# An order of its own for every engine at the end of a stage, with four chunks of the next stage's work made there

**Profile.** How to read it: one execution, slowest core, us unless ns; L and a number is a source line. 1 busy time by engine, 2 the same in 40 slices (tenths; PEclk the granted TensorE clock), 3 DMA queues, 4 the chain that set the end, 5 groups by cost and what they waited for, 6 DMA issues and landing times.

```text
span 727.3 us, 15461 instructions; the slowest of 8 cores (722.1 to 727.3 us)
## 1 busy us (share of the span) xinstructions
PE 683.8 (94%) x4149; PEld 542.3 (75%) x4149; DVE 577.6 (79%) x963; ACT 459.9 (63%) x1101; POOL 249.0 (34%) x324
## 2 busy tenths in 40 slices
PE   4599999999978999999979999999998999999996
PEld 3588888888856889989867888888875555555553
DVE  5989999999226777777744589989985899999974
ACT  2467667666615666666656877878775656565653
POOL 4010010010002545555523366766750233323232
PEclk9899999999968999999999999999999999999999
DMA  7994233332424555555313233232420578787887
GB/s 191 230 253 150 88 104 102 91 101 87 131 74 131 175 174 163 175 173 162 114 43 119 88 99 107 89 112 92 115 62 1 73 90 113 91 114 93 111 129 118
DMA packets 60722, 85.89 MB, mean 118 GB/s; under 512 B 5592, under 2 KB 24032, under 8 KB 60640
## 3 DMA queue, kind: packets, MB, share of 16 engines
q1 hardware_dynamic: 46896, 60.25, 27.4%
q0 software_dynamic: 13744, 24.67, 22.0%
HBM read 51.86 MB, written 40.89 MB: 128 GB/s over the span
## 4 chain that ended last, share of the span: by engine, by line
PE 85%; DVE 5%; issue 3%; DMA 3%; ACT 2%; DVEq 0%; SPq 0%; POOL 0%; ACTq 0%; POOLq 0%
PE bank L853 8%; PE bank L694 5%; PE bank L729 4%; PE bank L696 4%; PE bank L716 4%; PE bank L940 4%; PE bank L864 4%; PE bank L723 4%; PE bank L913 4%; PE bank L914 4%; PE bank L830 4%; PE bank L752 4%; PE bank L922 4%; PE bank L840 4%; PE bank L889 3%; PE bank L956 3%
## 5 line engine op out<-in xcount | busy, mean ns | idle before, releaser
L1558 DVE SCALAR_TENSOR_TENSOR ring<-plane_a,taps,ring 128x1024 f32<-128x1024 f32 x112 | 151.4, 1356 | 4.5
L1324 DVE SCALAR_TENSOR_TENSOR ring<-plane_a,taps,ring 128x1024 f32<-128x1024 f32 x105 | 132.8, 1277 | 6.6 <-PE bank L696 4.3
L1715 POOL TENSOR_TENSOR ring_r<-ring,ring_r 128x512 fp32r<-128x512 f32 x31 | 39.9, 1286 | 118.8 <-ACT ring_r L1065 118.8
L1694 POOL DMA_DIRECT2D ring_r<-in_patches x32 | 16.9, 534 | 148.3 <-PE bank L696 148.3
L1759 POOL DMA_DIRECT2D out<-ring x30 | 25.6, 855 | 117.6 <-DVE ring L1644 96.5
L853 PEld LDWEIGHTS bank<-ring,squares 128*128 128x128 f32 x256 | 48.1, 190 | 19.7 <-issue 14.1
L853 PE MATMUL bank<-ring,squares 128*128 128x260 f32 x256 | 61.4, 383 | 0.8 <-DVE ring L1539 0.8
L1539 DVE TENSOR_TENSOR ring<-ring,bank 128x260 f32<-128x260 f32 x128 | 45.8, 420 | 16.0 <-ACT ring L1145 13.5
L694 PE MATMUL bank<-ring,plane_a 128*128 128x128 f32 x256 | 57.6, 308 | 0.0
L1013 ACT ACTIVATE ring<-bank 128x128 f32<-128x128 f32 x128 | 33.7, 278 | 29.5 <-PE bank L696 29.5
L696 PE MATMUL bank<-squares,ring 128*128 128x128 f32 x256 | 50.9, 281 | 0.0
(11 more groups left out here) (206 smaller groups left out, 1872.8 us busy)
## 6 DMA issues: line engine op xcount, KB each, us to landing
out<-ring POOLq DMA_DIRECT2D x60, 256.0 KB, 5.0
ring<-x_scratch SPq DMA_DIRECT2D x34, 256.0 KB, 2.7
ring_r<-in_patches POOLq DMA_DIRECT2D x32, 256.0 KB, 3.1
q_scratch<-ring SPq DMA_DIRECT2D x32, 256.0 KB, 2.0
ring<-q_scratch SPq DMA_DIRECT2D x32, 256.0 KB, 3.3
ring<-in_x SPq DMA_DIRECT2D x32, 256.0 KB, 3.7
x_scratch<-ring SPq DMA_DIRECT2D x32, 256.0 KB, 2.2
out<-x_scratch SPq DMA_DIRECT2D x30, 256.0 KB, 3.4
```

Of the source, the lines that this page charges most:

```text
L1324: v.scalar_tensor_tensor(out=eight(parts(n)), in0=tap_rows(n, own[m]), scalar=taps0[:, own[m]:own[m] + 1], in1=eight(parts(n) if m else se ...
L1558: v.scalar_tensor_tensor(out=eight(convs_v(n)), in0=tap_rows(edge_pair(n), own[m]), scalar=taps1[:, own[m]:own[m] + 1], in1=eight(convs_v( ...
L1715: g.tensor_tensor(rounded(x1_low(t)), flat(x1_out(t)), rounded(x1_high(t)).bitcast(F32), ALU.subtract).then_inc(x1_low_done, 1)
```

**Timings so far.**

| what | before |
|---|---|
| median of 3 runs | 728.11 us |
| the profiled execution, its time | 728.86 us |
| its span, slowest core | 727.3 us |
| TensorE (PE) busy | 683.8 us, 94% of the span |
| VectorE (DVE) busy | 577.6 us, 79% |
| ScalarE (ACT) busy | 459.9 us, 63% |
| GpSimd (POOL) busy | 249.0 us, 34% |
| chain that ended last, by engine | PE 85%, DVE 5%, issue 3%, DMA 3%, ACT 2% |
| PE busy in 360 to 365, 365 to 370, 370 to 375 us | 3.74, 3.60, 3.59 us of 5 |
| PE busy in 405 to 420 us, each 5 us | 5.00 us of 5 |

**Task.**

```python
qkv = conv1x1(W_qkv, x)                       # x is x1 here; q_s, k_s, v_s its thirds
v_s_conv = depthwise_conv3x3(v_s, W_dw)
attn = softmax(einsum('bhcn,bhdn->bhcd', q, k) * scale_s)   # over all pixels
out_s = conv1x1(W_proj_s, einsum('bhcd,bhdn->bhcn', attn, v) + v_s_conv)
spatial_weights = conv1x1(W_ff2, gelu(conv1x1(W_ff1, x)))
out_f = conv1x1(W_proj_f, irfft2(rfft2(x) * rfft2(spatial_weights)))
return x + out_s * sigmoid(gate_f(out_s)) + out_f * sigmoid(gate_s(out_f))
```

**Modification.** From the second stage's last reading on, the round-wise lists of TensorE, ScalarE, VectorE and GpSimd end after round 30, and each engine goes on with a list written out call by call. Four chunks of v, those that the third stage made in its steps 4 to 7, are made in these lists (`make_held_v`): one from the chunk of x1 that still lies in the ring, three from x1 read back by `load_held`. ScalarE saves them in the ring (`save_held_v`), and the SyncE queue copies them to the frame by DMA once the columns have freed it (`copy_held`). The last but one product of ff1 and the last one of ff2 go to other banks. In the third stage `make_v` and `save_v` skip the four chunks, and the copies of x1 to the output for these no longer wait for a v.

```diff
+        held_chunks = (3, 4, 5, 2)
+        def held_v(n): return {3: 24, 4: 26, 5: 25, 2: 27}[n]
+        def held_x1(n): return {3: x1_out(STEPS - 3), 4: 27, 5: 28, 2: 29}[n]
+        def held_bank(n): return {3: 1, 4: 0, 5: 1, 2: 3}[n]
...
+        def ff1_bank(t): return 3 if t == STEPS - 2 else 5
+        def spatial_bank(t): return 2 if t == STEPS - 1 else 6
+        def v_number(t): return t if t < 2 else t - len(held_chunks)
+        def made_later(t): return t not in held_chunks
...
+            def load_held(t):
+                if t == STEPS - 4:
+                    for i in range(3):
+                        moved(sp, x1_stored, STEPS - 6 + i)
+                        done(sp, read_made, STEPS - 3 + i)
+                        sp.dma_start(flat(held_x1(held_chunks[1 + i])), x1_d[chunk_of(STEPS - 6 + i)]).then_inc(held_loaded[i], 16)
+            skewed([(4, store_x1), (0, after(4, load_chunk)), (4, load_held)])
...
+            sp.wait_ge(held_made, len(held_chunks))
             def load_x1(t):
-                done(sp, v_made, t, 2)
-                sp.dma_start(flat(x1_in(t)), x1_d[edge(t)]).then_inc(x1_loaded[t % 4], 16)
+                if made_later(t):
+                    done(sp, v_made, v_number(t), 2)
+                    sp.dma_start(flat(x1_in(t)), x1_d[edge(t)]).then_inc(x1_loaded[v_number(t) % 4], 16)
                 if t < STEPS - 2:
                     sp.dma_start(image_rows(out, edge(t)), x1_d[edge(t)]).then_inc(out_seeded[t % 4], 16)
-            skewed([(0, load_x1)])
+            def copy_held(t):
+                if t == 7:
+                    for n in sorted(held_chunks):
+                        done(sp, cols_made, n + 2)
+                        sp.wait_ge(held_saved, len(held_chunks))
+                        sp.dma_start(rows_of(inner_a, edge(n)), four(flat(held_v(n)))).then_inc(held_copied[n - 2], 16)
+            skewed([(0, load_x1), (0, copy_held)])
...
             def make_ff1(t):
                 x1_low_made(pe, t)
-                done(pe, gelu_done, t, 1)
-                mm_split(bank[:, 5, :], (high("ff1"), low("ff1")), (rounded(x1_high(t)), rounded(x1_low(t)))
+                if t < STEPS - 2:
+                    done(pe, gelu_done, t, 1)
+                elif t == STEPS - 2:
+                    done(pe, x1_done, t + 1)
+                else:
+                    done(pe, gelu_done, t, 2)
+                mm_split(bank[:, ff1_bank(t), :], (high("ff1"), low("ff1")), (rounded(x1_high(t)), rounded(x1_low(t)))
                          ).then_inc(ff1_made, 1)
             def add_gram(t):
...
             def make_s(t):
                 done(pe, gelu_done, t)
-                s_pair_read(pe, t - 1)
+                if t < STEPS - 1:
+                    s_pair_read(pe, t - 1)
+                else:
+                    all_done(pe, projected)
+                    done(pe, out_low_done, t)
                 for k in range(4):
                     to = in_place(t, k)
-                    last = mm(bank[:, 6, to * 128:(to + 1) * 128], flat(gelu(t))[:, k * 128:(k + 1) * 128],
+                    last = mm(bank[:, spatial_bank(t), to * 128:(to + 1) * 128], flat(gelu(t))[:, k * 128:(k + 1) * 128],
                               weight("ff2"), start=True, stop=True)
                 last.then_inc(s_made, 1)
-            def add_gram_early(t):
-
-                if t < STEPS - 2:
-                    add_gram(t)
-
-            def add_gram_late(t):
-
-                if t >= STEPS - 2:
-                    add_gram(t)
-
-            skewed([(0, read_out), (1, turn_out), (2, project), (3, turn_x1), (4, make_ff1), (5, add_gram_early), (5, make_s),
-                    (5, add_gram_late)])
+            def make_held_v(n):
+                i = held_chunks.index(n)
+                if n == 3:
+                    done(pe, x1_done, STEPS - 3)
+                else:
+                    pe.wait_ge(held_loaded[i - 1], held_moved)
+                if n == 2:
+                    done(pe, gelu_done, STEPS - 2)
+                else:
+                    done(pe, divided, STEPS - 1)
+                    at_least(pe, held_saved, i - 1)
+                mm(bank[:, held_bank(n), :], weight("v1"), flat(held_x1(n)), start=True, stop=True).then_inc(held_made, 1)
+            skewed([(0, read_out), (1, turn_out), (2, project), (3, turn_x1), (4, make_ff1), (5, add_gram), (5, make_s)],
+                   rounds=STEPS - 1)
+            read_out(31)
+            add_gram(26)
+            project(29)
+            turn_x1(28)
+            turn_out(30)
+            make_s(26)
+            make_ff1(27)
+            add_gram(27)
+            turn_x1(29)
+            make_held_v(3)
+            make_s(27)
+            turn_out(31)
+            project(30)
+            make_ff1(28)
+            add_gram(28)
+            make_held_v(4)
+            make_s(28)
+            project(31)
+            make_ff1(29)
+            turn_x1(30)
+            make_ff1(30)
+            make_s(29)
+            add_gram(29)
+            make_held_v(5)
+            turn_x1(31)
+            make_ff1(31)
+            make_s(30)
+            add_gram(30)
+            make_s(31)
...
+                if t == 0:
+                    pe.wait_ge(held_saved, 2)
                 for k in range(4):
                     last = mm(bank[:, 0, k * 128:(k + 1) * 128], plane_x[:, edge(t) * GROUP + k, :],
                               square("col_fwd"), start=True, stop=True)
                 last.then_inc(cols_x_made, 1)
                 if t == 0:
+                    add_gram(31)
+                    make_held_v(2)
+                    pe.wait_ge(held_saved, 3)
...
-                if t >= first_v:
+                if t >= first_v and made_later(t - first_v):
...
+            def save_held_v(n):
+                act.wait_ge(held_made, held_chunks.index(n) + 1)
+                op(flat(held_v(n)), bank[:, held_bank(n), :], ACT.Copy).then_inc(held_saved, 1)
+            skewed([(1, copy_out), (3, copy_x1_t), (5, keep_s), (4, make_gelu), (2, round_x1)], rounds=STEPS - 1)
+            copy_x1_t(28)
+            copy_out(30)
+            make_gelu(27)
+            keep_s(26)
+            round_x1(29)
+            copy_x1_t(29)
+            keep_s(27)
+            copy_out(31)
+            make_gelu(28)
+            round_x1(30)
+            save_held_v(3)
+            keep_s(28)
+            make_gelu(29)
+            save_held_v(4)
+            copy_x1_t(30)
+            round_x1(31)
+            keep_s(29)
+            make_gelu(30)
+            copy_x1_t(31)
+            make_gelu(31)
+            keep_s(30)
+            save_held_v(5)
...
+                if t == 0:
+                    save_held_v(2)
...
-            skewed([(0, divide), (1, cut_out), (2, add_x), (3, at_end(cut_last_x1)), (3, at_end(clear_edges)), (5, pair_s_ahead),
-                    (3, pair_x), (3, cut_gram), (5, pair_s_on)])
+            skewed([(0, divide), (1, cut_out), (2, add_x), (3, pair_x), (3, cut_gram), (5, pair_s)], rounds=STEPS - 1)
+            divide(31)
+            add_x(29)
+            cut_gram(28)
+            cut_out(30)
+            pair_s(27)
+            add_x(30)
+            cut_out(31)
+            pair_x(29)
+            cut_gram(29)
+            add_x(31)
+            clear_edges()
+            cut_gram(30)
+            cut_last_x1()
+            pair_s(29)
+            pair_x(31)
+            cut_gram(31)
+            pair_s(31)
...
-            skewed([(3, before_last(cut_x1)), (4, odd_x), (6, odd_s)])
+            skewed([(3, before_last(cut_x1)), (4, odd_x), (6, odd_s)], rounds=STEPS - 1)
+            odd_x(27)
+            cut_x1(28)
+            odd_s(25)
+            cut_x1(29)
+            odd_s(27)
+            odd_x(29)
+            cut_x1(30)
+            odd_s(29)
```

More of the change, by code:

```diff
@@ L133, in chunks_for, with skewed @@
     return 1 + max(2 * c if c < STEPS // 2 else 2 * (STEPS - 1 - c) + 1 for c in rows)
-def skewed(stages):
+def skewed(stages, rounds=None):
     deepest = max(lag for lag, _ in stages)
-    for i in range(STEPS + deepest):
+    for i in range(STEPS + deepest if rounds is None else rounds):
         for lag, stage in stages:
@@ L359, in s_bank, with v_saved_for @@
         def s_bank(t): return (0, 5, 7)[t % 3]
+        def ff1_bank(t): return 3 if t == STEPS - 2 else 5
+        def spatial_bank(t): return 2 if t == STEPS - 1 else 6
+        def v_number(t): return t if t < 2 else t - len(held_chunks)
+        def made_later(t): return t not in held_chunks
+        def v_saved_for(eng, chunks):
+            eng.wait_ge(v_saved, max(chunks - len(held_chunks), 2))
+            for s in held_copied[0:min(chunks, 6) - 2]:
+                eng.wait_ge(s, held_moved)
         def small_out():
@@ L478, in conv_seq_kernel @@
         gated = stage("gated")
+        held_made, held_saved = sem("held_made"), sem("held_saved")
         last_packed = sem("last_packed")
@@ L517, in conv_seq_kernel @@
         last_stored = sem("last_stored")
```

(38 more changed lines are left out.)

**Effect.** New time over old: 0.9937, so faster.

The kernel takes 723.22 us after the change, the median of 4 runs (722.87 to 723.87), beside 727.86 us of the kernel before in the same runs (727.35 to 728.52). The ratio is 0.9937, with a 95% interval of 0.992 to 0.9954.

The account below looks back on a forecast made before the run. TensorE was taken to set the time, with waits at the second stage's end and none in the third stage. Gain 3.44 + 1.7 - 0.9 = 4.2 us, so 723.9 us, range 721.3 to 726.6.

Parts of the forecast that it names:

- The term for the second stage's end: End of second stage: 4.49 us of TensorE waits nearly all fill, so the third stage gets going 1.7 us sooner.
- The filling of the waits: End of second stage: four chunks of v, 3.44 us, and reordered work fill nearly all 4.49 us of TensorE gaps.
- The term for the third stage: Third stage: four v taken out save 4 x 0.86 = 3.44 us of TensorE chain, less 0.9 us.
- The loop: Third-stage steps without v: 2.67 us between rows products against 2.92 us of copy and multiplication; 0.9 us taken off.
- no gap at all: Third stage: TensorE never idles, so a chunk of v costs a step 0.86 us of the chain.
- The danger named: Second stage's end: early pair_s(27) on VectorE holds the last chain; 5 us longer tail gives 730 us; slower 0.06.

**Why the prediction was right, and which terms were off.**

The prediction was 723.9 us, a gain of 4.2 us; measured were 723.22 us and 4.64 us by the medians, and by the trace 4.30 us on the slowest core and 4.05 us on the seven others. The direction and the total were right. The split of the total was not.

**Main cause.** Most of the gain is the new order, not the v. With the order alone, and all v back in the third stage, the kernel took 725.1 us against 727.93 us, 2.83 of 4.64 us, and the end of the second stage, from the last reading to the first columns, fell from 22.97 to 19.61 us. TensorE works through its list in order, so a wait holds back ready work that stands behind it; before the change 1.40 us of waiting stood ahead of the last turn_x1 (the transpose of the last chunk of x1), with ff1(30), gram(29) and s(29) behind it. The new order does these first. The turn itself is no earlier (16.53 us after the last reading in the changed kernel and 15.66 with the order alone, against 15.12 before), but in the changed kernel the columns follow 3.39 us after it and not 7.85. Moving this one turn behind the three, with the two new banks for ff1(30) and s(31), gave 2.11 of the 3.36 us with the other engines' lists unchanged.

The Trainium skill, page "PSUM — Partial Sum Buffer", section "Engine vs sequencer instructions", says that matmuls start and complete in program order. The trace agrees: with the turn moved and the old bank, the wait only went from the turn to ff1(30), 1.40 us to 1.41 us.

**The term for the second stage's end was too small.** The prediction said that the third stage would get going 1.7 us sooner: 4.49 us of waits filled, less 3.44 us for the four v, and some 0.65 us of small restart gaps. To the second columns it was 2.78 us on the slowest core (25.81 to 23.03) and 2.51 us on the others (25.81 to 23.30). The lines below are for that stretch: before, after, with the order alone, and with the v in the old order (length, then busy time of PE).

```profile
353.36:379.17 25.81, 20.98 (x146) 17.89 (x145) 14.86 (x32) 15.07 (x31) 10.10 (x8) 1.00 0.11 42
...
352.28:375.31 23.03, 22.88 (x152) 19.45 (x153) 14.60 (x31) 16.37 (x33) 10.35 (x8) 1.00 0.23 80
...
352.73:375.19 22.46, 21.08 (x147) 18.03 (x145) 14.51 (x31) 15.31 (x30) 10.17 (x8) 1.00 0.13 48
...
351.86:378.04 26.18, 24.09 (x154) 19.11 (x153) 14.54 (x31) 16.43 (x33) 10.08 (x8) 1.00 0.22 73
```

The waits did fill, as the prediction said: TensorE's idle time fell from 4.83 to 0.15 us. But the order alone brought it to 1.38 us, so it was chiefly the order that took the waits away and not the v. What was mis-sized is the price of the v: charged with 3.44 less 0.65 us, they came with only 1.90 us more busy time (20.98 to 22.88), while in the old order it grew by 3.11 us (to 24.09). Why they cost less in the new order no run here splits; the ends of matmuls are modelled in the profile, so short waits can stand inside the busy time.

Of the banks the prediction said nothing, though the filling rests on them in part. With the old banks put back into the changed kernel the stretch to the first columns grew by 0.95 to 1.02 us, with waits of 0.46 us for gelu(29) and 0.42 us for the copy of s(30) back in the trace.

The Trainium skill, page "Perfetto Trace Analysis", section "Matmuls", advises that independent matmul groups rotate through PSUM banks, so that reading one out overlaps the next group. The trace agrees, with that 1 us.

**The filling of the waits was right.** Four v are 3.44 us of TensorE, and the prediction put them into the waits. In the old order, with the v placed at the waits, the stretch to the second columns grew by only 0.37 us (25.81 to 26.18); in the new order, by 0.57 us on the slowest cores and 0.85 us on the others.

**The term for the third stage was too large.** The prediction took 3.44 us out of it and allowed 0.9 us for steps that run into the loop of rows (TensorE), copy (ScalarE) and multiplication (VectorE), behind which the next rows wait. From the second columns to step 9 it gave back 1.52 us, so 1.92 us were lost and not 0.9. The loop was the right bound: the prediction set 2.67 us of other work against 2.92 us of copy and multiplication, read in one step that had a small operation of the attention in it. Without any, the loop left 2.80 us between the rows (4.56 - 1.76), and the two bare steps took 4.56 us instead of 4.43 (5.29 - 0.86), 0.13 us lost in each. What it missed is that the steps are not alike, and that the first two hold more small operations inside the loop: 0.29 us of VectorE and a small product of 0.46 us on TensorE ahead of the rows in one, 0.36 and 0.29 us of VectorE in the other. Most of that had been covered by v, and without v the rows waited for it; the steps gave 0.36 and 0.01 us, 0.50 and 0.85 us less than the 0.86 of a v. With these operations six steps later, where a v still stands, the same four steps took 18.23 us instead of 19.55, and by step 16 the kernel was 1.46 us ahead of the changed one. The trace of before had a sign of it: in the two steps ahead of the four TensorE waited 0.24 and 0.29 us for the multiplication although a v was made there, so "no gap at all" in the third stage held only from step 4 on. The remaining 0.32 us of the loss lies ahead of the four steps, 0.29 us of it in the step from the second columns (3.62 to 3.91 us); its cause stays open.

**The two errors had opposite signs.** 0.8 to 1.1 us too little for the second stage's end and 1.0 us too much for the third stage nearly cancel. The total was right in part by luck.

**The danger named did exist.** The prediction feared that pair_s(27), placed early in VectorE's list, would hold the last additions. VectorE did wait 2.89 us there, for a copy of s by ScalarE, and the last addition of x began 12.64 us after the last reading (364.92 - 352.28), against 11.18 us before (364.54 - 353.36). The timeline of VectorE after the change:

```profile
360.63 0.69 DVE L1543 TENSOR_TENSOR plane_a<-ring,bank 128x512 f32<-128x512 f32 x1 [2.89 <-ACT ring L1175]
...
364.92 0.75 DVE L1519 SCALAR_TENSOR_TENSOR ring<-bank,vectors,ring 128x512 f32<-128x512 f32 x1 [1.08 <-PE bank L693]
```

Little of it reached TensorE, which had other work ready for that while: 0.15 us of idle time from the last reading to the first columns.

Still open is what makes up the other 1.25 us of the order (20.86 - 19.61, to the first columns). Some 0.56 us of it is TensorE's gram(31), which the whole order puts behind the first columns, where it lengthens nothing: from the first to the second columns it is 2.85 us with this gram and 2.84 us without. The rest, further moves on TensorE and those of ScalarE, VectorE and GpSimd, was not tried one by one.

**What to carry to other kernels.**

Where an engine waits at the end of a stage, look first at what stands ready behind the wait: moving that ahead can shorten the stage although the awaited work comes no sooner, and it may need another buffer, or the wait only moves to the next instruction. Work taken out of a busy stage is worth its length only down to the next loop: before you count it, add up that loop for each step by itself, with the small operations that fall into some steps only.

**What was not expected of the hardware.**

The slowest core is decided earlier than the change acts. Before the change the last reading began at 348.24 us on the earliest core and at 353.36 us on the slowest, afterwards at 347.35 and 352.28 us, and the spans of the cores after lie between 717.3 and 722.0 us. From that reading to the end it is 373.9 to 374.0 us on every core before and 369.7 to 370.0 us on every core after, so what sets the cores apart comes ahead of it. The stretch from the first to the second columns, too, is 3.11 to 3.12 us on every core after, and 2.84 to 2.85 us on every core before. Spans of single cores differ by as much as the whole gain; stretches between two marks on one core repeat to some hundredths of a microsecond where no load was waited for.
